# The causal mask of the diagonal score blocks: from identity matmuls to an in-place VectorE add, in a replanned transformer layer

## The chip, the cores and the metric

One Trainium2 chip, one core of it. The metric is the device time of one execution in microseconds (us); lower is better. The core has TensorE (PE: matmuls, and the weight loads ahead of them, PEld), VectorE (DVE), ScalarE (ACT), GpSimd (POOL) and SyncE (SP, which here only issues transfers).

## The reference

```python
x = L0_attn_x                                   # 8 x 512 x 512, float32
xn = layernorm(x)
qkv = xn @ Wqkv.T ; rotary positions on q and k # 16 heads of 32
scores = q k^T / sqrt(32) + mask                # mask: -inf above the diagonal
attn = softmax(scores) @ v ; a = attn @ WO.T
g = (xn @ gate_w.T) * gate_s ; u = (xn @ up_w.T) * up_s      # 1408 wide
f = ((silu(g) * u) @ down_w.T) * down_s
return x + a + f
```

## The kernel before

Everything is computed in float32 accuracy from pairs of float16 numbers, a high half (HI) and a low half (LO); a product of two such pairs is three matmuls (`TERMS`), or two where the low half of the inner weights is known to be zero, which is the case in this data (a flag read at run time chooses). So each value that goes into a matmul is first rounded by ScalarE (`..._hi`) and then subtracted by VectorE or GpSimd (`..._lo`).

The work goes batch by batch (8 of them), and in a batch over 4 groups of 4 heads. The steps of every engine stand in a fixed order, written out by hand as one text per engine (`FIRST_PE`, `BATCH_PE`, `FIRST_DVE`, ...): `FIRST_...` for batch 0, `BATCH_...` repeated for the others. A number -1 in it means the batch before, 1 and 2 later ones. Each engine waits in this order on semaphores; nothing is reordered at run time.

For one group `a` the scores come in three rounds `r`: the query tile 3 against all 512 keys (round 0, 128x512 a head); tile 2 against 384 keys and tile 0 against 128 (round 1); tile 1 against 256 keys (round 2). The four heads of a round fill the four PSUM banks of `ps_s`, the only such buffer: `scores` of a round waits until the exponentials of the round before have read it. A round runs as follows:

1. `scores` (PE, L516): 12 matmuls a query tile with 32 rows of the array each (4 heads, 3 terms), and then (L521) for each of the 4 heads and each query tile one 128x128 bfloat16 matmul of `ident_b` with `mask`, accumulated onto the diagonal block: it adds -1e30 above the diagonal. The last of them increments `scored`.
2. `max` (DVE): a maximum over the keys for each query tile (L734), then one small `tensor_scalar` (L737) turns maxima into the exponent's shift and increments `shift_done`.
3. `exp` (ACT, L870), two heads at a time, with the row sums as accumulator reads; `p_hi` (ACT, L883) and `p_lo` (DVE, L753) split the result; `turn_p` (SP) transposes both halves by DMA; `values` (PE, L538) multiplies by v into `ps_v`.

After round 2 of a group, `inverse` (DVE) takes the reciprocal of the sums in place (L744) and scales it by a constant into `inverse` (L746); `inverse_hi` (ACT, L889) and `inverse_lo` (POOL) spread it over the heads into the end of the low half that the last `turn_p` transposes; `join` (POOL) and `norm` (DVE, L759) apply it to `ps_v`, `a_hi` and `a_lo` split the result.

The other PE steps are `project_qk`, `project_v` (12 matmuls each, L483, L500), `gate` and `up` (8 each, L570, L582; 11 chunks a batch), `down0` and `down1` (L596, 12 and 10 matmuls, 4 token tiles a batch), `out` (L613, 12), and `turn_x` (L460, 4 transposes of normalised x). `ps_a` serves `turn_x`, `project_qk` and half of `project_v`; `ps_v` serves `values` and the other half; `ps_f0` and `ps_f1` serve gate, up, down and out. At the end of a batch, `project_v:1.1` waits for `norm:0.3`, and that for `values:0.3.2`.

Of the kernel before, what the change touches and what calls it, by code (L numbers as in the profile page):

```python
# [44 lines left out]
CONSTS = 7  # L45
# [42 lines left out]
    project_v:0.0 project_v:0.1 w_check:g3 w_check:d5 scores:0.0.0 project_v:0.2 w_check:g4 w_check:g5 project_v:0.3  # L88
    project_qk:0.1.0 w_check:g6 scores:0.0.1 w_check:g7 w_check:g8 w_check:g9 project_qk:0.1.1 w_check:g10
    scores:0.0.2 values:0.0.0 project_qk:0.2.0 w_check:d0 w_check:d1 w_check:d2 scores:0.1.0 project_qk:0.2.1  # L90
    w_check:d3 values:0.0.1 w_check:d4 turn_flag scores:0.1.1 known gate:0.0 up:0.0 values:0.0.2 project_qk:0.3.0
    gate:0.1 up:0.1 scores:0.1.2 values:0.1.0 project_qk:0.3.1 gate:0.2 up:0.2 turn_x:1.0 scores:0.2.0 gate:0.3
    values:0.1.1 up:0.3 gate:0.4 up:0.4 scores:0.2.1 gate:0.5 values:0.1.2 up:0.5 gate:0.6 up:0.6 gate:0.7 up:0.7
    scores:0.2.2 gate:0.8 values:0.2.0 up:0.8 gate:0.9 up:0.9 scores:0.3.0 gate:0.10 up:0.10 values:0.2.1 turn_x:1.1
    scores:0.3.1 down0:0.0 values:0.2.2 turn_x:1.2 down1:0.0 down0:0.1 turn_x:1.3 down1:0.1 down0:0.2 scores:0.3.2
    project_qk:1.0.0 values:0.3.0 down1:0.2 project_qk:1.0.1 values:0.3.1 down0:0.3 project_v:1.0 values:0.3.2
# [19 lines left out]
    rope_cos:0.2.1 w_lo:o0 flag rope_swap:0.2.1 w_lo:o1 max:0.1.1 p_lo:0.1.0.0 times_gate:0.0 p_lo:0.1.0.1
    times_up:0.0 norm:0.0 row rope_cos:0.3.0 rope_swap:0.3.0 times_gate:0.1 max:0.1.2 times_up:0.1 p_lo:0.1.1.0
    p_lo:0.1.1.1 rope_cos:0.3.1 rope_swap:0.3.1 times_gate:0.2 times_up:0.2 inverse:0.1 max:0.2.0 p_lo:0.1.2.0
    times_gate:0.3 p_lo:0.1.2.1 times_up:0.3 x_stats:1.2 times_gate:0.4 times_up:0.4 max:0.2.1 p_lo:0.2.0.0
    times_gate:0.5 times_up:0.5 norm:0.1 p_lo:0.2.0.1 times_gate:0.6 times_up:0.6 times_gate:0.7 times_up:0.7  # L120
    max:0.2.2 p_lo:0.2.1.0 times_gate:0.8 p_lo:0.2.1.1 times_up:0.8 inverse:0.2 times_gate:0.9 times_up:0.9
    max:0.3.0 p_lo:0.2.2.0 times_gate:0.10 x_lo:1.0 p_lo:0.2.2.1 times_up:0.10 x_lo:1.1 x_stats:1.3 max:0.3.1
    p_lo:0.3.0.0 p_lo:0.3.0.1 x_lo:1.2 norm:0.2 down_scale:0.0 x_stats:2.0 p_lo:0.3.1.0 down_scale:0.1 x_stats:2.1
    x_lo:1.3 p_lo:0.3.1.1 max:0.3.2 rope_cos:1.0.0 rope_swap:1.0.0 inverse:0.3 p_lo:0.3.2.0 down_scale:0.2
    p_lo:0.3.2.1 rope_cos:1.0.1 rope_swap:1.0.1 norm:0.3 v_lo:1.0 down_scale:0.3
"""
BATCH_DVE = """
    v_lo:0.1 max:0.0.0 v_lo:0.2 rope_cos:0.1.0 p_lo:0.0.0.0 max:0.0.1 rope_swap:0.1.0 p_lo:0.0.0.1 add_out:-1.0
    add_out:-1.1 v_lo:0.3 rope_cos:0.1.1 rope_swap:0.1.1 p_lo:0.0.1.0 max:0.0.2 p_lo:0.0.1.1 add_out:-1.2
    rope_cos:0.2.0 rope_swap:0.2.0 inverse:0.0 add_out:-1.3 max:0.1.0 p_lo:0.0.2.0 p_lo:0.0.2.1 times_gate:0.0  # L130
    rope_cos:0.2.1 rope_swap:0.2.1 times_up:0.0 p_lo:0.1.0.0 times_gate:0.1 max:0.1.1 p_lo:0.1.0.1 times_gate:0.2
    times_up:0.1 norm:0.0 rope_cos:0.3.0 rope_swap:0.3.0 times_up:0.2 max:0.1.2 p_lo:0.1.1.0 times_gate:0.3
    p_lo:0.1.1.1 times_up:0.3 rope_cos:0.3.1 rope_swap:0.3.1 inverse:0.1 times_gate:0.4 times_up:0.4 max:0.2.0
    p_lo:0.1.2.0 times_gate:0.5 p_lo:0.1.2.1 times_up:0.5 x_stats:1.2 times_gate:0.6 times_up:0.6 max:0.2.1
# [942 lines left out]
```

## Time and profile before

| | |
|---|---|
| median of 3 runs | 1133.45 us (1132.11 to 1133.5) |
| the profiled execution's own time | 1135.57 us |
| its span in the profile | 1133.8 us |
| busy: PE, DVE, ACT, POOL | 1030.3, 847.8, 692.4, 581.3 us |
| mean granted TensorE clock | 0.962 of full speed |

The busy times are unions over the span of each engine; PEld overlaps PE. Matmuls are pipelined, so the printed length of one (some 220 ns for 128 columns) is not what it adds to a row of them: what a step adds is read from one start to the next. In rows of the timeline the idle time before a group and what ended it stand in brackets; "issue" is a wait for nothing that the profile shows.

### The profile page before, as it was taken

To read this page: it belongs to the slowest core of one execution; us is meant where nothing else is said; L and a number is where in the kernel's file an instruction comes from. 1 tells how busy PE (TensorE), PEld (TensorE's weight loads), DVE (VectorE), ACT (ScalarE), POOL (GpSimd) and SP (SyncE) were. 2 spreads that over 40 slices of the span, in tenths; PEclk is the share of its full clock that TensorE was granted. 3 is DMA by queue.
4 is the path that set the end of the run, shared out by engine and by line. 5 is a ranking of instruction groups with operands and counts; after the bars stand their busy time and mean duration, and the time that the engine had idled before them with its cause. 6 is when DMAs were issued, how large, how long until landed. Compare 5 with 4: busy or idle time off the path is not lost.

```text
span 1133.8 us, 24979 instructions
## 1 busy us (share of the span) xinstructions
PE 1030.3 (91%) x9797; PEld 491.6 (43%) x9797; DVE 847.8 (75%) x1105; ACT 692.4 (61%) x1644; POOL 581.3 (51%) x483
## 2 busy tenths in 40 slices
...
GB/s 361 186 66 89 103 149 73 140 92 114 146 67 135 84 126 145 86 111 100 154 74 140 94 112 149 48 135 99 112 159 75 103 112 114 101 114 102 85 136 88
DMA packets 384854, 132.72 MB, mean 117 GB/s; under 512 B 368864, under 2 KB 368864, under 8 KB 384736
## 3 DMA queue, kind: packets, MB, share of 16 engines
...
## 4 chain that ended last, share of the span: by engine, by line
PE 61%; DVE 15%; DMA 10%; issue 8%; POOL 3%; SPq 1%; ACT 1%; DVEq 0%; POOLq 0%; ACTq 0%
PE ps_f L570 11%; PE ps_f L596 11%; PE ps_f L582 9%; PE ps_a L483 9%; DMA pT<-p_lo_s 9%; PE ps_f L613 7%; DVE p_lo_s L753 5%; PE ps_v L500 3%; PE ps_s L516 3%; PE ps_v L538 3%; DVE top L734 3%; PE ps_s L521 2%; DVE w_all L665 2%; PE ps_a L500 2%; DVE inner L770 2%
## 5 line engine op out<-in xcount | busy, mean ns | idle before, releaser
L870 ACT ACTIVATE probs<-ps_s,shift_p 128x384 f32<-128x384 f32 (+3 forms) x512 | 263.3, 527 | 135.1 <-DVE p_lo_s L753 85.6
L753 DVE TENSOR_TENSOR p_lo_s<-probs,p_hi_s 128x1024 f16<-128x1024 f32 (+1 forms) x192 | 238.8, 1259 | 21.9 <-DMA pT<-p_lo_s 20.9
L959 POOL TENSOR_TENSOR x_sin<-x_sin,rope_s 128x512 f32<-128x512 f32 x64 | 95.5, 1492 | 248.1 <-DVE x_sin L723 248.1
L734 DVE TENSOR_REDUCE top<-ps_s 128x4 f32<-128x2048 f32 (+3 forms) x128 | 187.3, 1484 | 17.0 <-PE ps_s L521 16.3
L483 PE MATMUL ps_a<-xT,w_all 128*128 128x512 f16 x768 | 182.2, 388 | 5.7 <-DVE x_sin L723 4.2
L570 PE MATMUL ps_f<-xT,w_all 128*128 128x512 f16 x704 | 168.3, 382 | 11.2 <-DVE inner L764 7.5
L992 POOL TENSOR_TENSOR hT<-inner,hT 128x512 f16<-128x512 f32 x88 | 108.6, 1234 | 123.1 <-ACT hT L909 122.5
L883 ACT ACTIVATE p_hi_s<-probs 128x1024 f16<-128x1024 f32 (+1 forms) x192 | 168.7, 915 | 0.9
L582 PE MATMUL ps_f<-xT,w_all 128*128 128x512 f16 x704 | 167.7, 381 | 0.4
L596 PE MATMUL ps_f<-w_all,hT 128*128 128x512 f16 x640 | 155.7, 397 | 0.4 <-POOL hT L992 0.4
L483 PEld LDWEIGHTS ps_a<-xT,w_all 128*128 128x128 f16 x768 | 74.3, 100 | 95.0 <-issue 7.1
L582 PEld LDWEIGHTS ps_f<-xT,w_all 128*128 128x128 f16 x704 | 67.8, 98 | 85.6 <-DVE inner L770 7.0
L870 ACT ACTIVATION_READ_ACCUMULATOR probs<-ps_s,shift_p 128x1 f32 x512 | 104.8, 205 | 0.0
L570 PEld LDWEIGHTS ps_f<-xT,w_all 128*128 128x128 f16 x704 | 65.3, 98 | 87.8 <-DVE inner L764 13.8
L964 POOL TENSOR_TENSOR x_cos<-x_cos,x_sin 128x512 f32<-128x512 f32 x64 | 97.4, 1522 | 3.7
L969 POOL TENSOR_TENSOR qkT<-x_cos,qkT 128x512 f16<-128x512 f32 x64 | 94.8, 1486 | 4.7 <-ACT qkT L857 4.7
L596 PEld LDWEIGHTS ps_f<-w_all,hT 128*128 128x128 f16 x640 | 62.3, 101 | 75.1 <-issue 13.8
L538 PE MATMUL ps_v<-pT,v 128*32 128x128 f16 x3840 | 74.5, 228 | 19.3 <-DMA pT<-p_lo_s 19.3
L516 PE MATMUL ps_s<-qkT 32*128 32x512 f16 (+3 forms) x1536 | 71.3, 302 | 22.0 <-ACT probs L870 22.0
L613 PE MATMUL ps_f<-w_all,aT 128*128 128x512 f16 x384 | 88.1, 384 | 3.0 <-POOL aT L987 3.0
L902 ACT ACTIVATE inner<-ps_f,smalls 128x512 f32<-128x512 f32 x88 | 60.2, 684 | 42.3 <-PE ps_f L570 41.6
L770 DVE SCALAR_TENSOR_TENSOR inner<-inner,smalls,ps_f 128x512 f32<-128x512 f32 x88 | 65.3, 742 | 23.0 <-PE ps_f L582 21.9
...
## 6 DMA issues: line engine op xcount, KB each, us to landing
...
pT<-p_hi_s SPq DMA_TRANSPOSE x96, 4.3
pT<-p_lo_s SPq DMA_TRANSPOSE x96, 4.4
...
```

Source lines behind the costliest of these rows:

```text
L483: last = nc.tensor.matmul(ps_a[:, :], mine, xT[:, xp, k, :], start=(k == 0 and (xp, wp) == TERMS[0]), stop=(k == KT - 1 and (xp, wp) == TE ...
L516: nc.tensor.matmul(ps_s[:, h, at:at + width], qkT[rows, par, 0, qp, i * P:(i + 1) * P], qkT[rows, par, 1, kp, 0:width], start=(n == 0 and ...
L538: last = nc.tensor.matmul(ps_v[h * HD:(h + 1) * HD, i, :], v[:, vp, j, g * P + h * HD:g * P + (h + 1) * HD], pT[:, n % 2, pp, (h * WIDTH[r ...
L570: last = nc.tensor.matmul(ps_f[0][:, :], weight(f"g{c}", wp)[:, k * P:(k + 1) * P], xT[:, xp, k, :], start=(k == 0 and (xp, wp) == inner_t ...
L582: last = nc.tensor.matmul(ps_f[1][:, :], weight(f"g{c}", wp)[:, (KT + k) * P:(KT + k + 1) * P], xT[:, xp, k, :], start=(k == 0 and (xp, wp ...
L596: last = nc.tensor.matmul(ps_f[t % 2][:, :], hT[:, t, hp, c, :], weight(f"d{c // 2}", wp)[:, c % 2 * DIM:(c % 2 + 1) * DIM], start=(c == 0 ...
L613: last = nc.tensor.matmul(ps_f[t % 2][:, :], aT[:, ap, g, t * P:(t + 1) * P], weight(f"o{g // 2}", wp)[:, g % 2 * DIM:(g % 2 + 1) * DIM], ...
L734: last = nc.vector.tensor_reduce(top[:, SLOT[i], :], ps_s[:, :, at:at + (i + 1) * P], AX.X, ALU.max)
L753: nc.vector.tensor_tensor(p_half(LO, r)[:, heads, :], probs[:, heads, 0:WIDTH[r]], p_half(HI, r)[:, heads, :], ALU.subtract).then_inc(p_lo, 1)
L870: last = nc.scalar.activation(probs[:, h, cols], ps_s[:, h, cols], ACT.Exp, bias=shift_p[:, SLOT[i], h:h + 1], scale=SCORE, accum_out=sums ...
L883: nc.scalar.activation(p_half(HI, r)[:, heads, :], probs[:, heads, 0:WIDTH[r]], ACT.Copy).then_inc(p_hi, 1)
L992: nc.gpsimd.tensor_tensor(hT[:, :, LO, c, :], inner[:, c % 2, :].rearrange("p (t q) -> p t q", t=TILES), hT[:, :, HI, c, :], ALU.subtract) ...
```

## The change

- `scores` loses the identity matmuls; the last score matmul of a query tile ends its accumulation and increments `scored`.
- `max` first adds `mask` to the diagonal block of all four heads with one `tensor_tensor` for each query tile (128x4x128 float32, PSUM to PSUM, in place), waits for it, and then takes the maxima. Its small `tensor_scalar` is gone.
- A new ScalarE step `shift_max` computes the shift from the maxima with an Identity activation (bias from a new constant `log_scale`).
- `inverse` is the reciprocal alone, and `inverse_hi` scales it in place on ScalarE before it spreads it.
- The order of all five engines is another one.

```diff
             def scores(a, r):
 ...
-                            nc.tensor.matmul(ps_s[:, h, at:at + width], qkT[rows, par, 0, qp, i * P:(i + 1) * P],
-                                             qkT[rows, par, 1, kp, 0:width], start=(n == 0 and (qp, kp) == TERMS[0]),
-                                             stop=False, skip_group_check=True)
-                for n, (i, at) in enumerate(ROUNDS[r]):
-                    for h in range(GH):
-                        last = nc.tensor.matmul(ps_s[:, h, at + i * P:at + (i + 1) * P], ident_b[:, :], mask[:, :],
-                                                start=False, stop=True, skip_group_check=True)
+                            last = nc.tensor.matmul(ps_s[:, h, at:at + width], qkT[rows, par, 0, qp, i * P:(i + 1) * P],
+                                                    qkT[rows, par, 1, kp, 0:width], start=(n == 0 and (qp, kp) == TERMS[0]),
+                                                    stop=(qp, kp) == TERMS[-1], skip_group_check=True)
                 last.then_inc(scored, 1)
 ...
             def maxima(a, r):
                 for i, at in ROUNDS[r]:
+                    diagonal = ps_s[:, :, at + i * P:at + (i + 1) * P]
+                    nc.vector.tensor_tensor(diagonal, diagonal, mask[:, :].rearrange("p (h k) -> p h k", h=1).broadcast_to(
+                        [P, GH, P]), ALU.add).then_inc(masked, 1)
+                dve.wait_ge(masked, TILES * a + sum(len(ROUNDS[k]) for k in range(r + 1)))
+                for i, at in ROUNDS[r]:
                     last = nc.vector.tensor_reduce(top[:, SLOT[i], :], ps_s[:, :, at:at + (i + 1) * P], AX.X, ALU.max)
                 last.then_inc(max_done, 1)
-                dve.wait_ge(max_done, n + 1)
-                nc.vector.tensor_scalar(shift_p[:, SLOTS[r], :], top[:, SLOTS[r], :], -SCORE,
-                                        float(np.log(P_SCALE)), ALU.mult, ALU.add).then_inc(shift_done, 1)
 
             def inverses(a):
 ...
-                nc.vector.reciprocal(sums[:, :, :], sums[:, :, :]).then_inc(inv_raw, 1)
-                dve.wait_ge(inv_raw, a + 1)
-                nc.vector.tensor_scalar(inverse[:, :, :], sums[:, :, :], I_SCALE, None, ALU.mult).then_inc(inv_done, 1)
+                nc.vector.reciprocal(inverse[:, :, :], sums[:, :, :]).then_inc(inv_done, 1)
 ...
+            def shift_max(a, r):
+                act.wait_ge(max_done, 3 * a + r + 1)
+                nc.scalar.activation(shift_p[:, SLOTS[r], :], top[:, SLOTS[r], :], ACT.Identity, bias=log_scale[:, 0:1],
+                                     scale=-SCORE).then_inc(shift_done, 1)
 ...
             def inverse_hi(a):
                 act.wait_ge(inv_done, a + 1)
+                nc.scalar.activation(inverse[:, :, :], inverse[:, :, :], ACT.Copy, scale=I_SCALE).then_inc(inv_scaled, 1)
+                act.wait_ge(inv_scaled, a + 1)
```

Of the orders, PE's for batches 1 to 7:

```diff
 BATCH_PE = """
-    scores:0.0.0 project_v:0.2 project_v:0.3 project_qk:0.1.0 scores:0.0.1 out:-1.0 out:-1.1 project_qk:0.1.1
-    out:-1.2 scores:0.0.2 project_qk:0.2.0 values:0.0.0 out:-1.3 scores:0.1.0 gate:0.0 project_qk:0.2.1 up:0.0
-    gate:0.1 up:0.1 scores:0.1.1 values:0.0.1 gate:0.2 values:0.0.2 project_qk:0.3.0 gate:0.3 up:0.2 scores:0.1.2
-    project_qk:0.3.1 up:0.3 gate:0.4 up:0.4 scores:0.2.0 gate:0.5 turn_x:1.0 up:0.5 values:0.1.0 gate:0.6 up:0.6
-    scores:0.2.1 gate:0.7 up:0.7 values:0.1.1 values:0.1.2 gate:0.8 up:0.8 gate:0.9 up:0.9 scores:0.2.2 gate:0.10
-    up:0.10 values:0.2.0 scores:0.3.0 turn_x:1.1 values:0.2.1 down0:0.0 down1:0.0 scores:0.3.1 down0:0.1 turn_x:1.2
-    values:0.2.2 down1:0.1 turn_x:1.3 down0:0.2 down1:0.2 project_qk:1.0.0 scores:0.3.2 down0:0.3 values:0.3.0
-    project_qk:1.0.1 values:0.3.1 down1:0.3 project_v:1.0 values:0.3.2 project_v:1.1
+    scores:0.0.0 down0:-1.3 values:-1.3.2 down1:-1.3 project_v:0.1 project_v:0.2 scores:0.0.1 project_v:0.3
+    project_qk:0.1.0 out:-1.0 project_qk:0.1.1 out:-1.1 scores:0.0.2 out:-1.2 project_qk:0.2.0 out:-1.3 scores:0.1.0
+    gate:0.0 up:0.0 project_qk:0.2.1 values:0.0.0 values:0.0.1 gate:0.1 scores:0.1.1 up:0.1 project_qk:0.3.0
+    values:0.0.2 gate:0.2 up:0.2 gate:0.3 up:0.3 project_qk:0.3.1 scores:0.1.2 gate:0.4 up:0.4 values:0.1.0 gate:0.5
+    up:0.5 scores:0.2.0 gate:0.6 up:0.6 turn_x:1.0 values:0.1.1 gate:0.7 up:0.7 scores:0.2.1 gate:0.8 values:0.1.2
+    up:0.8 gate:0.9 up:0.9 gate:0.10 scores:0.2.2 up:0.10 values:0.2.0 turn_x:1.1 scores:0.3.0 values:0.2.1
+    turn_x:1.2 turn_x:1.3 scores:0.3.1 project_qk:1.0.0 values:0.2.2 down0:0.0 down1:0.0 down0:0.1 project_qk:1.0.1
+    scores:0.3.2 values:0.3.0 down1:0.1 down0:0.2 project_v:1.0 values:0.3.1 down1:0.2
```

The orders of the others follow it. VectorE's between `max:0.2.2` and `max:0.3.1` becomes `p_lo:0.2.1.0 x_lo:1.0 p_lo:0.2.1.1 x_lo:1.1 inverse:0.2 x_stats:1.3 max:0.3.0 p_lo:0.2.2.0 p_lo:0.2.2.1 x_lo:1.2 times_gate:0.10 times_up:0.10 x_stats:2.0 x_lo:1.3`; ScalarE's from `shift_max:0.2.2` on becomes `h_hi:0.8 h_hi:0.9 exp:0.2.2.0 x_hi:1.1 exp:0.2.2.1 tanh:0.10 p_hi:0.2.2.0 p_hi:0.2.2.1 inverse_hi:0.2 normalise:1.2 normalise:1.3 shift_max:0.3.0 x_hi:1.2 exp:0.3.0.0 exp:0.3.0.1 x_hi:1.3`. On SyncE the `store` and `load_res` of tiles 2 and 3 move to the start of the next batch. GpSimd's `join`, `add_x` and `a_lo` of a batch's end do too.

## Rows read from the trace of the kernel before

**Rows 1.** The page: busy us and share of the span.

```profile
PE 1030.3 (91%) x9797; PEld 491.6 (43%) x9797; DVE 847.8 (75%) x1105; ACT 692.4 (61%) x1644; POOL 581.3 (51%) x483
```

**Rows 2.** The page: chain that ended last, by engine.

```profile
PE 61%; DVE 15%; DMA 10%; issue 8%; POOL 3%; SPq 1%; ACT 1%; DVEq 0%; POOLq 0%; ACTq 0%
```

**Rows 3.** The chain in order of time: start us, us, what.

```profile
606.16 0.44 PE ps_s L516 x12
...
609.52 0.78 PE ps_v L538 x48
...
614.09 1.73 PE ps_f L570 x8
615.81 2.59 PE ps_a L483 x12
...
623.58 0.77 PE ps_s L516 x24
```

**Rows 4.** Timeline: first scores of batches 1 and 7.

```profile
189.29 0.82 PE L516 MATMUL ps_s<-qkT 32*128 32x512 f16 x12
...
989.75 0.83 PE L516 MATMUL ps_s<-qkT 32*128 32x512 f16 x12
```

**Rows 5.** Windows: length, busy us by engine (x instructions), granted clock, DMA share, GB/s.

```profile
640.00:660.00 20.00, 19.23 (x238) 9.31 (x237) 18.73 (x26) 14.69 (x34) 12.95 (x10) 1.00 0.48 90
```

**Rows 6.** Timeline of PE at a round 0: start, us, instructions.

```profile
585.55 0.83 PE L516 MATMUL ps_s<-qkT 32*128 32x512 f16 x12
586.31 0.40 PE L521 MATMUL ps_s<-mask,ident_b 128*128 128x128 bf16 x4
586.55 2.75 PE L500 MATMUL ps_a<-w_all,xT 128*128 128x512 f16 x12
```

**Rows 7.** VectorE's groups by shape: busy us, mean ns, idle before.

```profile
L753 DVE TENSOR_TENSOR p_lo_s<-probs,p_hi_s 128x512 f16<-128x512 f32 x64 | 68.5, 1097 | 3.2 <-DMA pT<-p_lo_s 2.6 <-ACT p_hi_s L883 0.6
...
L716 DVE TENSOR_TENSOR x_cos<-ps_a,rope_s 128x512 f32<-128x512 f32 x64 | 43.8, 684 | 48.3 <-PE ps_a L483 45.0 <-POOL qkT L969 3.1
...
L737 DVE TENSOR_SCALAR shift_p<-top 128x4 f32<-128x4 f32 x64 | 34.7, 542 | 2.2
...
L746 DVE TENSOR_SCALAR inverse<-sums 128x16 f32<-128x16 f32 x32 | 22.3, 698 | 1.1
```

**Rows 8.** All 96 of L737: ns, shortest/median/longest.

```profile
L737 DVE TENSOR_SCALAR shift_p<-top x96: 169/363/1120, 44.0 to 1104.7; 128x4 f32<-128x4 f32 x64, 128x8 f32<-128x8 f32 x32
```

**Rows 9.** ScalarE's smallest activation, in its groups by shape.

```profile
L914 ACT ACTIVATE lo_any<-smalls 128x1 f32<-128x1 f32 x1 | 0.2, 203 | 0.2 <-POOL minus L1010 0.2
```

**Rows 10.** Timeline of all engines from scores 2.2 to scores 3.1, batch 4.

```profile
666.04 0.51 PE L516 MATMUL ps_s<-qkT 32*128 32x256 f16 x12
...
668.11 1.16 POOL L992 TENSOR_TENSOR hT<-inner,hT 128x512 f16<-128x512 f32 x1 [1.25 <-ACT hT L909]
668.17 1.12 DVE L737 TENSOR_SCALAR shift_p<-top 128x4 f32<-128x4 f32 x1
...
673.77 0.83 PE L516 MATMUL ps_s<-qkT 32*128 32x512 f16 x12 [2.66 <-ACT probs L870]
...
675.18 2.29 DVE L734 TENSOR_REDUCE top<-ps_s 128x4 f32<-128x2048 f32 x1 [0.32 <-PE ps_s L521]
...
677.12 1.47 PE L538 MATMUL ps_v<-pT,v 128*32 128x128 f16 x48 [1.03 <-DMA pT<-p_lo_s]
...
678.39 0.69 ACT L870 ACTIVATE probs<-ps_s,shift_p 128x512 f32<-128x512 f32 x1 [0.70 <-DVE p_lo_s L753]
...
678.52 5.87 PE L596 MATMUL ps_f<-w_all,hT 128*128 128x512 f16 x20
...
684.76 0.83 PE L516 MATMUL ps_s<-qkT 32*128 32x384 f16 x24
```

**Rows 11.** Timeline of PE at the turn of batches 4 and 5.

```profile
714.74 0.52 PE L538 MATMUL ps_v<-pT,v 128*32 128x128 f16 x24 [2.07 <-DMA pT<-p_lo_s]
716.67 3.60 PE L500 MATMUL ps_v<-w_all,xT 128*128 128x512 f16 x8 [1.42 <-DVE rows L759]
```

More of the change, by code:

```diff
@@ L87 @@
     turn_x:0.0 turn_x:0.1 turn_x:0.2 turn_x:0.3 project_qk:0.0.0 w_check:g0 project_qk:0.0.1 w_check:g1 w_check:g2
[L88 to L96, printed above, removed]
@@ L97 @@
-    down1:0.3 project_v:1.1
+    project_v:0.0 project_v:0.1 project_v:0.2 scores:0.0.0 project_v:0.3 w_check:g5 w_check:g4 w_check:d5 w_check:g3
+    w_check:g6 project_qk:0.1.0 w_check:g7 scores:0.0.1 w_check:g8 w_check:g9 w_check:g10 project_qk:0.1.1
+    w_check:d0 scores:0.0.2 values:0.0.0 project_qk:0.2.0 w_check:d1 w_check:d2 scores:0.1.0 w_check:d3
+    project_qk:0.2.1 values:0.0.1 w_check:d4 turn_flag scores:0.1.1 known gate:0.0 values:0.0.2 up:0.0
+    project_qk:0.3.0 gate:0.1 up:0.1 scores:0.1.2 values:0.1.0 gate:0.2 project_qk:0.3.1 up:0.2 scores:0.2.0
@@ L98 @@
+    gate:0.3 values:0.1.1 up:0.3 gate:0.4 up:0.4 scores:0.2.1 turn_x:1.0 gate:0.5 values:0.1.2 up:0.5 gate:0.6
+    up:0.6 gate:0.7 up:0.7 values:0.2.0 gate:0.8 up:0.8 scores:0.2.2 gate:0.9 up:0.9 gate:0.10 scores:0.3.0 up:0.10
+    values:0.2.1 turn_x:1.1 scores:0.3.1 values:0.2.2 turn_x:1.2 down0:0.0 down1:0.0 turn_x:1.3 down0:0.1
+    project_qk:1.0.0 values:0.3.0 scores:0.3.2 down1:0.1 project_qk:1.0.1 down0:0.2 project_v:1.0 values:0.3.1
+    down1:0.2
 """
 BATCH_PE = """
-    scores:0.0.0 project_v:0.2 project_v:0.3 project_qk:0.1.0 scores:0.0.1 out:-1.0 out:-1.1 project_qk:0.1.1
@@ L116 @@
[L116 to L125, printed above, removed]
+    rope_swap:0.0.1 w_lo:p3 w_lo:g3 v_lo:0.0 w_lo:d5 w_lo:g4 v_lo:0.1 w_lo:g5 max:0.0.0 w_lo:g6 v_lo:0.2 v_lo:0.3
@@ new lines @@
+    times_up:0.1 row times_gate:0.2 rope_cos:0.3.1 inverse:0.1 times_up:0.2 max:0.2.0 p_lo:0.1.2.0 times_gate:0.3
+    p_lo:0.1.2.1 times_up:0.3 rope_swap:0.3.1 times_gate:0.4 times_up:0.4 max:0.2.1 times_gate:0.5 times_up:0.5
+    p_lo:0.2.0.0 p_lo:0.2.0.1 times_gate:0.6 x_stats:1.2 times_up:0.6 norm:0.1 times_gate:0.7 p_lo:0.2.1.0
+    times_up:0.7 times_gate:0.8 times_up:0.8 max:0.2.2 p_lo:0.2.1.1 times_gate:0.9 times_up:0.9 inverse:0.2
+    max:0.3.0 x_lo:1.0 p_lo:0.2.2.0 p_lo:0.2.2.1 x_lo:1.1 times_gate:0.10 times_up:0.10 x_stats:1.3 max:0.3.1
@@ L126 @@
+    p_lo:0.3.0.0 x_lo:1.2 p_lo:0.3.0.1 norm:0.2 down_scale:0.0 x_lo:1.3 x_stats:2.0 p_lo:0.3.1.0 rope_cos:1.0.0
+    rope_swap:1.0.0 max:0.3.2 p_lo:0.3.1.1 down_scale:0.1 x_stats:2.1 rope_cos:1.0.1 rope_swap:1.0.1 inverse:0.3
+    p_lo:0.3.2.0 p_lo:0.3.2.1
 """
 BATCH_DVE = """
-    v_lo:0.1 max:0.0.0 v_lo:0.2 rope_cos:0.1.0 p_lo:0.0.0.0 max:0.0.1 rope_swap:0.1.0 p_lo:0.0.0.1 add_out:-1.0
-    add_out:-1.1 v_lo:0.3 rope_cos:0.1.1 rope_swap:0.1.1 p_lo:0.0.1.0 max:0.0.2 p_lo:0.0.1.1 add_out:-1.2
@@ L130 @@
[L130 to L134, printed above, removed]
```

130 lines of the change are left out of this document (73 added, 57 removed).

## The prediction

> **What bounds the kernel now.** I read the page's busy times first. TensorE is busy for 1030 of 1134 us, VectorE for 848, ScalarE for 692 [rows 1]. The chain that ended last then says whether that busy time is also the path: 61% of it is TensorE, 15% VectorE, 10% transfers, 8% issue [rows 2]. So TensorE sets the pace over most of the span, with breaks.
>
> Next, the price of each PE step, from the chain in order of time: 12 matmuls of a projection take 2.59 us, 8 of gate or up 1.73, 48 of values 0.78, the scores of a round 0.77 (0.44 in round 2) [rows 3]. With `down0` and `out` as 12 matmuls (2.59), `down1` as 10 (2.16), the four transposes of `turn_x` at 0.44 and rounds 1 and 2 of values at 1.12 and 0.45, a batch is 16 x 2.59 + 22 x 1.73 + 4 x 4.75 + 4 x 0.44 + 4 x 2.36 (values) + 4 x 1.98 (scores) + 4 x 0.94 (mask, below) = 121.4 us. The batches start 133.4 us apart: (989.75 - 189.29) / 6 [rows 4]. So a batch loses 12.0 us to waiting and to matmuls at less than full clock.
>
> Where it loses them shows in two stretches. From scores 2.2 to scores 3.1 the timeline gives 684.76 - 666.04 = 18.7 us for 12.2 us of PE steps, a loss of 6.5 [rows 10]: PE waits 2.66 us for the exponentials of round 2.2 and 1.03 for a transpose; then the values take 1.47 us instead of 0.78, and 20 matmuls 5.87 us instead of some 4.5. These last two, some 2.0 us, are work at the lower of TensorE's two clocks (1.2 instead of 2.4 GHz), right behind the waits. The turn of the batch takes most of the rest, 133.4 - 121.4 - 6.5 = 5.5 us: PE waits 2.07 us for the last transpose and 1.42 for the norm that lets `project_v:1.1` into `ps_v` [rows 11], and again runs slowly behind it (8 matmuls in 3.60 us).
>
> The Trainium skill says the same of such waits (TensorE: Matmul & The Clock Gate, "HAM oscillation"): an array that waits on data goes cold and pays for it in the work after. The trace agrees, with the 5.87 us above, and so I charge 2.0 us to any stretch with several us of waiting, from the row.
>
> **What goes from TensorE.** Four mask matmuls stand between starts at 586.31 and 586.55, so 0.24 us, not the 0.40 that their row prints [rows 6]; eight I take at 0.46. A group has 0.24 + 0.46 + 0.24 = 0.94 us, 32 groups 30.1 us. The bounds: the printed 0.40 for four would make 512 x 0.1 = 51, and the columns alone (512 x 128 at 2.4 GHz) 27. I take 30, or 3.8 us a batch, because the row is start to start.
>
> The Trainium skill ("TensorEngine Tiling (Array Packing)", Key Properties) has a rule that speaks against a full gain: a change of tiling mode drains the array. In the row, the 12 score matmuls start 0.76 us before the mask, and carry that drain; it would stay, ahead of whatever comes next, so by the rule the gain is 30 us and not the 51 of the printed lengths, as the trace says too.
>
> **What comes to VectorE.** 128 adds of 128x512 float32 elements, PSUM to PSUM. There is none in the trace. The nearest, with one input in PSUM and one in SBUF, takes 684 ns, the dearest of this size 1097 [rows 7]. I exclude less than 0.6, since the row of 684 has the same number of elements. I take 0.68, since the 1097 reads both inputs from SBUF. That is 87 us (to 140). Away go 64 shifts at 542 ns, 32 at about their median of 363 and 32 scalings at 698: 34.7 + 11.6 + 22.3 = 68.6 us [rows 7, 8]. Net +19 us, VectorE at 867.
>
> But those small instructions are dear only because they wait: at 668.17 one takes 1.12 us and ends with the GpSimd instruction that began at 668.11 and took 1.16 [rows 10]; the shortest take 0.17 [rows 8]. The Trainium skill names the cause (GPSIMD Engine Reference, Key points): GpSimd shares its SBUF interfaces with VectorE instructions in a 2-port mode or with two SBUF inputs. By that rule the wait may pass on to the `p_lo` behind it, which has two SBUF inputs. As a mechanism of this kernel: only 128 x 0.17 = 22 us go, and VectorE's net is +65, 913 us of some 1110, or 82%. Still below TensorE's 90%. In the tightest window VectorE is busy for 18.73 of 20 us and TensorE for 19.23 [rows 5]; a group (33 us) gets +0.6 us net, or +2.0 by the other bound, and both fit into the 20% that VectorE has free over a batch. So I cost VectorE's load at nothing in itself; if that cover is gone, it costs what exceeds it.
>
> **What comes to ScalarE.** 96 shifts and 32 scalings at about 0.2 us [rows 9], 27 us, to 719 of 1110: covered. The shift waits where `exp` waited anyway, so nothing new queues behind it but two `p_hi`. The scaling adds 0.25 us ahead of `inverse_hi`, which has waited for a transpose until now.
>
> **The round's loop.** From `scores` to the first exponential a round 0 changes by -0.24 (mask) + 0.65 (add) - 0.17 to 0.54 (shift on VectorE) + 0.3 (shift on ScalarE): +0.2 to +0.5 us; round 1 (two adds) +0.9; round 2 like round 0. This counts only where PE waits for `ps_s`. Between consecutive scores the new order has 8 us or more of PE steps (9.3 to 15.1 before most of them), with two exceptions, side by side: 3.4 us between 2.2 and 3.0 (`up:0.10 values:0.2.0 turn_x:1.1`) and 2.8 between 3.0 and 3.1 (`values:0.2.1`, two `turn_x`). Before, these had 4.9 and 7.3, because `down0:0.0` and `down1:0.0` stood there.
>
> What these rounds need: round 2.2 took 673.77 - 666.04 = 7.7 us [rows 10]; with the 1.12 us shift gone and the add in, 7.3. Round 3.0 needs 0.77 (scores), 0.65 (add), 2.3 (maximum, 675.18), 0.3 (shift), 0.5 (`x_hi:1.2` ahead of it, a 128x512 activation like the exponential), 2.9 (four exponentials, from 678.39 on) and some 0.6 of VectorE's work ahead of `max:0.3.0`: 8.0. Then `project_qk:1.0.0` waits for `x_lo:1.3`, at the end of seven VectorE steps behind that maximum: 0.9. Sum 16.2 us for 6.2 us of PE steps: 10.0 lost, and 2.0 of low clock: 12.0, against 6.5 before. **+5.5 us a batch.**
>
> **The turn.** `values:-1.3.2` now stands behind `scores:0.0.0` and `down0:-1.3`, `project_v:0.1` behind `down1:-1.3`. The last transpose was 2.07 us late and the norm 1.42 behind it; 0.77 + 2.59 us of PE work now cover the first, 2.16 the second. Of the 5.5 us, about 1 stays (small waits in the gate and up steps). **-4.5 us a batch.** The stores and residual loads moved behind it are off PE's path: `out:-1.0` stands 15 us later.
>
> **Sum.** -3.8 + 5.5 - 4.5 = -2.8 us a batch, eight of them (start and tail taken as one) -22 us. Profiled: 1135.57 - 22 = 1113.6; that execution lay 2.1 us above the median, so 1111 us for the median, -2.0%.
>
> **The rivals.**
> - *The order is better than my walk.* If rounds 2.2 to 3.1 lose only the 6.5 us of before, a batch gains 3.8 + 4.5 = 8.3 us; seven turns and 30 us give 1133 - 61 = 1072 at the extreme, and about 1088 if half of it comes. For it: the walk adds every step in series, and an order that opens a larger break must close others. Against: 2.8 us of PE work cannot cover an 8 us round. Chance 0.23.
> - *Break-even.* The loop takes 2.8 us more than I say, 19.0 us from 2.2 to 3.1, as the 18.7 of before: 1133 us. Also the case in which the mask matmuls were covered. Chance 0.09.
> - *Slower: the single score buffer becomes the bound.* Place: scores 2.2 to 3.1. It decides from 19.0 us on. If GpSimd holds VectorE's `p_lo` in both rounds (1.0 us each), as the shared interface allows, and the adds cost 1.1 us, the stretch takes 16.2 + 2.0 + 0.8 + 1.5 for `x_lo` behind it = 20.5 us: +1.5 a batch, 1145 us. For it: VectorE is now in the middle of the loop twice. Against: 18.7 us of before already hold such waits. Chance 0.15.
>
> **The numbers.** My forecast, 1098 to 1123, has 0.53. The range reaches to 1085 and 1137, which leaves out half of the first rival and most of the last. A measurement of this kernel tells 0.2% (2.3 us) from no change. Faster: 0.53 + 0.23, and a little of break-even; slower: 0.15. Changes of both signs are in it, so the likeliest case's own range stands above.
>
> **What the profile would show.** PE busy near 990 to 1000 us, no L521, 512 instructions fewer. VectorE between 860 and 915, the add at 0.68 us. Between scores 2.2 and 3.1 some 16 us, with 3 to 4 us of waiting ahead of scores 3.0 and about 5 ahead of 3.1, and a low clock behind it. No wait of PE for a transpose or for the norm at the turn. Batches 130.6 us apart. Wrong would make it: an add far above 0.7 us, waits of gate and up for VectorE that grow to several us a batch, or a break elsewhere in the new order that I have not walked through.

## The result and the profile after

The changed kernel is slower: 1148.45 us median (1146.73 to 1152.3) against 1132.78 us for the kernel before on the same chip, a ratio of 1.016 (95% interval 1.012 to 1.020). The prediction was 1111 us, 1085 to 1137.

The page of the changed kernel, span 1145.3 us: busy time and chain by engine, to be laid beside [rows 1, 2].

```profile
PE 1008.8 (88%) x9285; PEld 466.5 (41%) x9285; DVE 895.2 (78%) x1105; ACT 724.3 (63%) x1772; POOL 551.5 (48%) x484
...
PE 62%; DVE 19%; issue 9%; DMA 4%; ACT 3%; POOL 1%; SPq 0%; DVEq 0%; ACTq 0%; POOLq 0%
```

TensorE has 512 instructions less, and VectorE's share of the chain has gone from 15% to 19%. The span grew while TensorE's busy time fell by 21 us: it waits more. (Its busy time was forecast near 990 to 1000 us; work at the lower clock is in the 1008.8.)

VectorE's and ScalarE's groups by shape, after; the first and the last two have no row before, the second and third answer to the `p_lo` rows [rows 7].

```profile
L737 DVE TENSOR_TENSOR ps_s<-ps_s,mask 128x512 f32<-128x512 f32 x128 | 85.9, 694 | 49.5 <-PE ps_s L522 48.4
...
L755 DVE TENSOR_TENSOR p_lo_s<-probs,p_hi_s 128x1024 f16<-128x1024 f32 x128 | 186.1, 1474 | 17.4 <-DMA pT<-p_lo_s 12.1 <-ACT p_hi_s L890 5.3
...
L755 DVE TENSOR_TENSOR p_lo_s<-probs,p_hi_s 128x512 f16<-128x512 f32 x64 | 74.1, 1184 | 4.2 <-ACT p_hi_s L890 2.4 <-DMA pT<-p_lo_s 1.7
...
L863 ACT ACTIVATE shift_p<-top,log_scale 128x4 f32<-128x4 f32 x64 | 18.8, 294 | 42.3 <-DVE top L741 41.8
...
L894 ACT ACTIVATE inverse<-inverse 128x16 f32<-128x16 f32 x32 | 6.7, 210 | 0.0
```

The add takes 694 ns. The small instructions are off VectorE, but `p_lo` has lengthened (its 128x1024 form took 1340 ns before).

The timeline of PE from scores 2.2 to the end of `project_qk:1.0.0`, batch 4, answers to [rows 10]; the first scores of batches 1 and 7 to [rows 4].

```profile
187.59 0.83 PE L522 MATMUL ps_s<-qkT 32*128 32x512 f16 x12
...
547.31 0.51 PE L522 MATMUL ps_s<-qkT 32*128 32x256 f16 x12
547.75 1.90 PE L584 MATMUL ps_f<-xT,w_all 128*128 128x512 f16 x8
549.58 0.85 PE L540 MATMUL ps_v<-pT,v 128*32 128x128 f16 x48
551.71 0.63 PE L466 MATMUL ps_a<-ident,x_in 128*128 128x128 f32 x4 [1.27 <-DVE xT L708]
554.61 0.83 PE L522 MATMUL ps_s<-qkT 32*128 32x512 f16 x12 [2.28 <-ACT probs L877]
558.17 1.47 PE L540 MATMUL ps_v<-pT,v 128*32 128x128 f16 x48 [2.73 <-DMA pT<-p_lo_s]
559.58 1.12 PE L466 MATMUL ps_a<-ident,x_in 128*128 128x128 f32 x4
562.20 1.09 PE L466 MATMUL ps_a<-ident,x_in 128*128 128x128 f32 x4 [1.50 <-DVE xT L708]
564.06 1.47 PE L522 MATMUL ps_s<-qkT 32*128 32x384 f16 x24 [0.77 <-ACT probs L877]
565.45 4.72 PE L489 MATMUL ps_a<-xT,w_all 128*128 128x512 f16 x12
...
995.54 0.83 PE L522 MATMUL ps_s<-qkT 32*128 32x512 f16 x12
```

Batches are now 134.7 us apart, (995.54 - 187.59) / 6, against 133.4. From scores 2.2 to 3.1 go 16.75 us, and everything from 558.17 on runs at or near the lower clock: the granted clock is 0.50 until `project_qk` and 0.57 in it, and its 12 matmuls take 4.72 us instead of 2.6.

What TensorE waited for, after and then before (total us, times, longest):

```profile
PE ps_s L522 <- ACT probs L877: 33.2, 17, 3.9
PE ps_f L572 <- DVE inner L766: 23.9, 24, 1.5
PE ps_a L466 <- DVE xT L708: 22.6, 16, 1.7
PE ps_v L540 <- DMA pT<-p_lo_s: 20.2, 11, 2.7
```

```profile
PE ps_s L516 <- ACT probs L870: 22.0, 9, 2.7
PE ps_v L538 <- DMA pT<-p_lo_s: 19.3, 15, 4.2
...
PE ps_v L500 <- DVE rows L759: 8.5, 6, 1.4
PE ps_f L570 <- DVE inner L764: 7.5, 17, 1.1
PE ps_a L460 <- DVE xT L706: 5.5, 4, 1.7
```

The wait for the norm at the turn has gone, as predicted. The gate's wait for VectorE has grown from 7.5 to 23.9 us.

To compare many kernels I use one account throughout. Between the starts of two consecutive `scores`, the PE steps in the order text have a price [rows 3]; the time between the starts less that price is lost, to waits or to the low clock. Means of batches 1 to 6, us a batch ("old order" is that of before, "new" that of the change):

| kernel | work | lost 0.0-1.1 | 1.1-2.2 | 2.2-3.1 | 3.1-3.2 | turn | lost, sum | period |
|---|---|---|---|---|---|---|---|---|
| before | 121.4 | 0.5 | 1.3 | 6.2 | 0.2 | 3.9 | 12.0 | 133.4 |
| after | 117.6 | 0.2 | 4.1 | 10.6 | 2.4 | -0.1 | 17.0 | 134.7 |
| e4: no mask, old order | 117.6 | 1.5 | 3.6 | 7.3 | 0.2 | 3.5 | 16.0 | 133.7 |
| e10: add only, old order | 117.6 | 2.5 | 5.5 | 7.1 | 0.4 | 4.2 | 19.7 | 137.3 |
| e1: all edits, old order | 117.6 | 1.6 | 3.4 | 6.9 | 0.2 | 3.2 | 15.3 | 132.9 |
| e5: small ones on ScalarE, old order | 121.4 | 0.4 | 0.2 | 3.3 | 0.2 | 2.7 | 6.9 | 128.2 |
| e6: as e5, no mask | 117.6 | 0.5 | 1.0 | 5.7 | 0.2 | 3.4 | 10.9 | 128.5 |
| e12: as e5, extra VectorE work | 121.4 | 0.5 | 2.5 | 6.0 | 0.2 | 2.7 | 11.9 | 133.2 |
| e2: code of before, new order | 121.4 | 0.1 | 1.7 | 9.9 | 2.3 | 0.0 | 14.0 | 135.4 |
| e11: as after, mask on TensorE | 121.4 | 0.1 | 1.4 | 9.2 | 2.6 | 0.0 | 13.3 | 134.7 |
| e3: as after, no mask | 117.6 | 0.2 | 1.4 | 10.1 | 2.6 | -0.1 | 14.1 | 131.8 |

The first two rows say where the time went: 3.8 us of work gone and 4.0 us saved at the turn, against 4.4 more in 2.2-3.1, 2.2 in 3.1-3.2 (the late `project_qk`), and 2.8 in 1.1-2.2, the stretch of gate and up. The last row, against "after", is the changed kernel without its adds: of the 2.9 us a batch that the adds cost there, 2.7 fall into 1.1-2.2.

### The profile page after: what moved, and what is told of

It is laid out like the page before. It is cut to its first block, busy times and chain, and to the rows that moved or that the text cites. A ratio compares the mean times of both kernels' runs of the same rounds, so it can differ in the third digit from the quotient of the medians.

```text
span 1145.3 us, 24084 instructions
## 1 busy us (share of the span) xinstructions
PE 1008.8 (88%) x9285; PEld 466.5 (41%) x9285; DVE 895.2 (78%) x1105; ACT 724.3 (63%) x1772; POOL 551.5 (48%) x484
## 4 chain that ended last, share of the span: by engine, by line
PE 62%; DVE 19%; issue 9%; DMA 4%; ACT 3%; POOL 1%; SPq 0%; DVEq 0%; ACTq 0%; POOLq 0%
PE ps_a L489 13%; PE ps_f L598 11%; PE ps_f L572 10%; PE ps_f L615 7%; PE ps_f L584 7%; DVE p_lo_s L755 7%; PE ps_s L522 5%; DVE ps_s L737 3%; PE ps_v L506 3%; DMA pT<-p_lo_s 3%; PE ps_a L506 3%; PE ps_v L540 3%; DVE top L741 3%; ACT probs L877 2%; DVE inner L766 2%
## 5 line engine op out<-in xcount | busy, mean ns | idle before, releaser
L755 DVE TENSOR_TENSOR p_lo_s<-probs,p_hi_s 128x1024 f16<-128x1024 f32 (+1 forms) x192 | 260.1, 1377 | 21.6 <-DMA pT<-p_lo_s 13.8
L970 POOL TENSOR_TENSOR x_sin<-x_sin,rope_s 128x512 f32<-128x512 f32 x64 | 82.1, 1283 | 244.9 <-DVE x_sin L725 244.9
L489 PE MATMUL ps_a<-xT,w_all 128*128 128x512 f16 x768 | 193.6, 406 | 4.3 <-DVE x_sin L725 2.9
L572 PE MATMUL ps_f<-xT,w_all 128*128 128x512 f16 x704 | 168.8, 383 | 29.1 <-DVE inner L766 23.9
L1003 POOL TENSOR_TENSOR hT<-inner,hT 128x512 f16<-128x512 f32 x88 | 116.2, 1325 | 116.1 <-ACT hT L918 115.6
L598 PE MATMUL ps_f<-w_all,hT 128*128 128x512 f16 x640 | 149.5, 383 | 0.0
L737 DVE TENSOR_TENSOR ps_s<-ps_s,mask 128x512 f32<-128x512 f32 x128 | 85.9, 694 | 49.5 <-PE ps_s L522 48.4
L489 PEld LDWEIGHTS ps_a<-xT,w_all 128*128 128x128 f16 x768 | 78.4, 103 | 107.0 <-issue 22.2
L522 PE MATMUL ps_s<-qkT 32*128 32x512 f16 (+3 forms) x1536 | 78.4, 326 | 33.4 <-ACT probs L877 33.2
L980 POOL TENSOR_TENSOR qkT<-x_cos,qkT 128x512 f16<-128x512 f32 x64 | 82.5, 1295 | 16.7 <-ACT qkT L859 16.7
L975 POOL TENSOR_TENSOR x_cos<-x_cos,x_sin 128x512 f32<-128x512 f32 x64 | 84.8, 1325 | 4.4
## 6 DMA issues: line engine op xcount, KB each, us to landing
w_all<-w_dram SPq DMA_DIRECT2D x23, 512.0 KB, 12.9
```

Of the source, the lines that this page charges most:

```text
L489: last = nc.tensor.matmul(ps_a[:, :], mine, xT[:, xp, k, :], start=(k == 0 and (xp, wp) == TERMS[0]), stop=(k == KT - 1 and (xp, wp) == TE ...
L522: last = nc.tensor.matmul(ps_s[:, h, at:at + width], qkT[rows, par, 0, qp, i * P:(i + 1) * P], qkT[rows, par, 1, kp, 0:width], start=(n == ...
L572: last = nc.tensor.matmul(ps_f[0][:, :], weight(f"g{c}", wp)[:, k * P:(k + 1) * P], xT[:, xp, k, :], start=(k == 0 and (xp, wp) == inner_t ...
L598: last = nc.tensor.matmul(ps_f[t % 2][:, :], hT[:, t, hp, c, :], weight(f"d{c // 2}", wp)[:, c % 2 * DIM:(c % 2 + 1) * DIM], start=(c == 0 ...
L737: nc.vector.tensor_tensor(diagonal, diagonal, mask[:, :].rearrange("p (h k) -> p h k", h=1).broadcast_to([P, GH, P]), ALU.add).then_inc(ma ...
L755: nc.vector.tensor_tensor(p_half(LO, r)[:, heads, :], probs[:, heads, 0:WIDTH[r]], p_half(HI, r)[:, heads, :], ALU.subtract).then_inc(p_lo, 1)
```

## The experiments

Two theories stood at first: that the new order was the harm, or the add. Each ratio is to the kernel before, on the same chip in the same call, with its 95% interval.

**e1.** The changed kernel's code, every order text of before, and `shift_max` ahead of the round's first `exp`:

```diff
 BATCH_ACT = """            # the text of before, and
-    ... exp:0.0.0.0 exp:0.0.0.1 ...
+    ... shift_max:0.0.0 exp:0.0.0.0 exp:0.0.0.1 ...
```

> All edits of the change (mask added by VectorE, shift and scaling on ScalarE), but every engine in the order of before; the new ScalarE step stands directly ahead of the first exponential of its round. Theory 'the order': the edits give back nearly all of TensorE's 30 us, and a few us go again because each round's loop is 0.2 to 0.9 us longer where TensorE waits for it: 1105 to 1112 us against 1133. Theory 'the add': VectorE's 128 adds in the middle of the score loop cost more than TensorE saves, whatever the order: 1133 us or more, up to the 1148 of the changed kernel.

Measured: 1.011 (1.009 to 1.013), 1140.8 us. The edits alone, in the order they were not planned for, already lose. The order cannot be the whole cause: on top of the edits it costs 0.5% (1.016 against 1.011). What it costs without the adds, e2 and e11 tell.

**e2.** The code of before in the changed kernel's order, `shift_max` dropped.

```diff
-BATCH_PE = """ scores:0.0.0 project_v:0.2 ...          # and the others: texts of before
+BATCH_PE = """ scores:0.0.0 down0:-1.3 values:-1.3.2 ...   # texts of after
```

> The code of before (mask matmuls, shift and scaling on VectorE) in the changed kernel's order. Theory 'the order': the order alone costs what the changed kernel lost and hid, so it is slower than both, 1160 to 1180 us. Theory 'the add': without the adds the new order is the better one, at or below 1133 us.

Measured: 1.018 (1.016 to 1.020), 1149.2 us. The new order is worse by itself as well; both expectations miss, the first in size.

**e3 and e4.** No mask at all, in the new and in the old order.

```diff
-                    nc.vector.tensor_tensor(diagonal, diagonal, mask[:, :]..., ALU.add).then_inc(masked, 1)      # e3
-                        last = nc.tensor.matmul(ps_s[:, h, at + i * P:at + (i + 1) * P], ident_b[:, :], mask[:, :], ...)   # e4
```

> The changed kernel without any mask (no add and no matmul; scores above the diagonal stay in, so the softmax runs over all loaded keys). Prices the adds in the new order. Theory 'the order': only the adds on the two tight rounds and some in the gate and up stretch count, about 2 us a batch, 1128 to 1138 us. Theory 'the add': most of the 87 us of adds shows, 1110 us or less.

> The kernel before without any mask (no mask matmuls, all else as before). Prices the 512 mask matmuls where they stood. If the start-to-start reading of 0.94 us a group is right and TensorE sets the pace, 1103 us, give or take 5; if they were covered by waits, 1125 us or more.

Measured: e3 0.990 (0.988 to 0.992), so the adds cost the changed kernel 2.6% of before, some 29 us; the time, 1119.0 us, lies between the two expectations. e4 1.005 (1.003 to 1.007), 1136.0 us: without its 512 mask matmuls the kernel before is not faster but a little slower. What I had called TensorE's pace gave nothing back. The account shows it: 3.8 us of work less, 4.0 us lost more: 1.0 in 0.0-1.1, 2.3 in 1.1-2.2 and 1.1 in 2.2-3.1, less 0.4 at the turn. TensorE's waits in e4:

```profile
PE ps_s L516 <- ACT probs L866: 24.4, 11, 2.9
PE ps_v L534 <- DMA pT<-p_lo_s: 21.3, 16, 4.7
PE ps_f L566 <- DVE inner L760: 21.2, 36, 3.1
```

The last is 21.2 us instead of 7.5. New theory: VectorE's fixed order, with its waits for GpSimd and for transposes, paces the stretch of gate and up; TensorE was only level with it.

**e5 and e6.** The small instructions on ScalarE, old order, mask on TensorE (e5) or none (e6).

```diff
# e5 against the kernel before
-                nc.vector.tensor_scalar(shift_p[:, SLOTS[r], :], top[:, SLOTS[r], :], -SCORE, ...)
-                nc.vector.tensor_scalar(inverse[:, :, :], sums[:, :, :], I_SCALE, None, ALU.mult)
+                nc.scalar.activation(shift_p[:, SLOTS[r], :], top[:, SLOTS[r], :], ACT.Identity, ...)
+                nc.scalar.activation(inverse[:, :, :], inverse[:, :, :], ACT.Copy, scale=I_SCALE)
```

> Order and mask matmuls of before; only the shift and the scaling of the inverse sums move to ScalarE, so VectorE loses 128 small instructions (22 us of their own, 68 us with their waits). Theory 'VectorE's queue': where gate, up and the score rounds overlap, VectorE's order with its waits sets the pace and TensorE has slack, which is why taking 30 us from TensorE gave nothing; then this kernel gains 0.5 to 2%, 1107 to 1124 us against 1129. Theory 'TensorE': no gain beyond 0.3%.

> As the kernel with the small instructions on ScalarE, but without any mask. Theory 'VectorE's queue': TensorE's 30 us are worth little more here than in the order of before, 0 to 10 us below the kernel with the mask matmuls. Theory 'TensorE': 20 to 30 us below it.

Measured: e5 0.980 (0.975 to 0.985), 1103.8 us: this half of the change, alone, beats both kernels. e6 0.976 (0.972 to 0.980), some 5 us below e5, which by these intervals is not clear of nothing. Here are e5's busy times on its page, and then the row of the long `p_lo` among its VectorE groups by shape:

```profile
PE 1012.6 (92%) x9797; PEld 486.8 (44%) x9797; DVE 797.8 (72%) x977; ACT 719.5 (65%) x1772; POOL 587.5 (53%) x484
```

```profile
L753 DVE TENSOR_TENSOR p_lo_s<-probs,p_hi_s 128x1024 f16<-128x1024 f32 x128 | 187.2, 1473 | 15.6 <-DMA pT<-p_lo_s 15.6
```

Of the 68 us of small instructions, VectorE's busy time lost 50 (847.8 to 797.8), and the 128 long `p_lo` took 17 back (170.2 to 187.2). The wait of gate for VectorE fell from 7.5 to 2.1 us, and the period by 5.2 us. Of these 5.2, 2.9 lie in 2.2-3.1, where round 2.2 of batch 4 took 6.59 us instead of 7.73, 1.1 in 1.1-2.2 and 1.2 at the turn. So the edit did two things at once, it unloaded VectorE and it shortened the way from the maximum to the exponentials; how much of the 2.0% is which was not tested apart.

**e9 and e14.** Every mask matmul issued twice, on the kernel before and on e5.

```diff
+                for again in range(2):
                     for n, (i, at) in enumerate(ROUNDS[r]):
```

> The kernel before with its mask matmuls issued twice (the mask is -2e30 then), so 30 us more for TensorE and nothing else. Theory 'TensorE': 1155 to 1162 us. Theory 'VectorE's queue': part of it lies in waits, 1135 to 1150 us.

> The best kernel so far with its mask matmuls issued twice: 30 us more for TensorE where VectorE has been relieved. If TensorE now sets the pace, 25 to 32 us more, 1.003 to 1.009 of before; if both queues still share it, 10 to 20 us.

Measured: e9 1.022 (1.017 to 1.026), 24 us more; between both expectations. e14 1.004 (1.000 to 1.008), so 2.4% of before, 27 us, above e5. TensorE's time is not free in either kernel: of 30 us added, 24 and 27 show (give or take 5 and 7). Only taking all of them away shows nothing in this order.

**e10.** The add on VectorE, the small instructions there too, old order.

```diff
+                    nc.vector.tensor_tensor(diagonal, diagonal, mask[:, :]..., ALU.add).then_inc(masked, 1)
-                        last = nc.tensor.matmul(ps_s[:, h, at + i * P:...], ident_b[:, :], mask[:, :], ...)
```

> Order of before; the mask is added by VectorE, but the shift and the scaling stay on VectorE, 87 us more for it and 30 less for TensorE. Against the kernel without a mask in the same order (1136 us) it shows what the adds cost. Theory 'VectorE's queue': a third to a half of the 87 us shows, 1160 to 1180 us. Theory 'TensorE': under 15 us, 1136 to 1150 us.

Measured: 1.039 (1.035 to 1.042). The adds cost 1.0387 - 1.0052 = 3.4% here, and 1.0111 - 0.9757 = 3.5% with the small ones on ScalarE: some 38 to 40 us for 86 us of adds, twice the same.

**e11.** The changed kernel with its mask back on TensorE.

```diff
-                    nc.vector.tensor_tensor(diagonal, diagonal, mask[:, :]..., ALU.add).then_inc(masked, 1)
+                        last = nc.tensor.matmul(ps_s[:, h, at + i * P:...], ident_b[:, :], mask[:, :], ...)
```

> The changed kernel with the mask back on TensorE (order and ScalarE steps of the change kept). If the add is the whole harm, this one lies where the kernel with the small instructions on ScalarE in the old order lies, 0.980 of before; if the new order costs 0.5 to 1.8% on its own, 0.985 to 0.998.

Measured: 1.006 (1.002 to 1.009), above both expectations. It differs from e5 in the order alone: the order costs 2.5% there. (It costs 0.5% with the adds, 1.4% without a mask, 1.8% with the old code.) And e3 is e11 without its mask matmuls: 0.990 against 1.006, 1.5% or some 17 us, and 2.9 us a batch of the 3.8 of work. So in the new order taking TensorE's work away does shorten the time; in the old one, with all of them gone, it did not.

**e12 and e13.** 128 extra VectorE instructions of the adds' size on e5, behind the maximum or ahead of it.

```diff
+                for i, at in ROUNDS[r]:          # behind max_done (e12); ahead of the maximum, which waits (e13)
+                    nc.vector.tensor_reduce(spare[:, SLOT[i], :], rope_s[:, 0, :]..., AX.X, ALU.max).then_inc(masked, 1)
```

> The best kernel so far (mask on TensorE, small instructions on ScalarE, old order; 0.980 of before) with 128 more VectorE instructions of 128x512 elements (a maximum over a constant, into a spare tile), each behind the round's maximum, when `max_done` has been signalled: the load of the adds without their place in the score loop. Theory 'load': as dear as the adds, 30 us or more, 1.007 or above. Theory 'place in the loop': under 10 us, below 0.989.

> The same 128 extra instructions, but where the adds stand: ahead of the maximum, which waits for them. Both theories: 1.01 to 1.02, some 35 us above the kernel without them, as the adds cost there. The gap to the kernel with them behind the maximum is what the place in the loop is worth.

Measured: e12 1.009 (1.005 to 1.013), e13 1.014 (1.006 to 1.021), against 0.980. The instruction took 674 and 680 ns:

```profile
L743 DVE TENSOR_REDUCE spare<-rope_s 128x4 f32<-128x512 f32 x128 | 83.7, 674 | 0.0
```

```profile
L740 DVE TENSOR_REDUCE spare<-rope_s 128x4 f32<-128x512 f32 x128 | 84.5, 680 | 20.5 <-PE ps_s L527 20.2
```

So 2.9% comes without the maximum waiting for the extra instructions; that it waits (e13) adds 0.5%, give or take 0.9, which is not told from nothing. Behind the maximum is not outside the score loop, though: the exponentials also wait for VectorE's `p_lo`, to have `probs` free, and the extra instruction stands ahead of it. ScalarE's wait for `p_lo`, in e5 and in e12:

```profile
ACT probs L875 <- DVE p_lo_s L753: 47.4, 58, 1.9
```

```profile
ACT probs L879 <- DVE p_lo_s L757: 95.7, 88, 2.7
```

Round 2.2 of batch 4 takes 7.66 us in e12 against 6.59 in e5. So the load acts wherever VectorE's fixed order is waited for, in the score loop through `p_lo` and in the stretch of gate and up (2.5 us lost instead of 0.2, and 6.0 instead of 3.3 in 2.2-3.1, part of it by the lower clock); it does not need the place ahead of the maximum.

**e15, e16 and e17.** What stayed open was where the 30 us go that e4 and e6 take from TensorE. One stretch differed most between e5 and e6: scores 3.0 to 3.1, batches 1 to 6 (length, PE busy (x), granted clock, DMA share, GB/s), first e5, then e6.

```profile
274.36:282.88 8.52, 7.42 (x90) 1.00 0.81 162
401.63:410.65 9.02, 7.43 (x92) 1.00 0.84 168
...
sum 53.43, PE 44.54; mean PE 7.42
```

```profile
274.85:284.70 9.85, 8.44 (x86) 0.83 0.78 155
400.41:410.86 10.45, 8.58 (x87) 0.84 0.75 152
...
sum 65.46, PE 53.42; mean PE 8.90
```

Four matmuls fewer, and 12 us more in six batches, at a granted clock of 0.70 to 0.84. Hence e15 and e16, on e5:

```diff
+                        if (a % GROUPS, r) >= (2, 2):     # e15; e16: < (2, 2); e17: no condition
                             last = nc.tensor.matmul(ps_s[:, h, at + i * P:...], ident_b[:, :], mask[:, :], ...)
```

> Mask on TensorE and small instructions on ScalarE in the old order, but mask matmuls only in the last four score rounds of each batch (2.2, 3.0, 3.1, 3.2); the other rounds run unmasked, 22 us less for TensorE. Theory 'the clock pays it back': the late rounds keep the full clock (1.00 between scores 3.0 and 3.1) and most of the 22 us shows, 0.960 to 0.967 of before. Theory 'waits all over': as the kernel without any mask, 0.975 to 0.980.

> The reverse: mask matmuls in all rounds but the last four of a batch, 9 us less for TensorE than with all. Theory 'the clock pays it back': the clock falls to 0.7 to 0.85 between scores 3.0 and 3.1, 1.5 to 2 us a batch, so no gain or a loss, 0.980 to 0.990 of before. Theory 'waits all over': 0.975 to 0.979.

> All mask matmuls, small instructions on ScalarE, old order, once more beside the two others: 0.980 of before again, 0.976 to 0.984.

Measured: e15 0.964 (0.960 to 0.968), 1091.3 us; e16 0.987 (0.982 to 0.991), 1114.4 us; e17 0.980 (0.974 to 0.987), 1105.7 us. The same windows, e15 and then e16:

```profile
399.12:408.08 8.96, 7.42 (x90) 1.00 0.85 170
...
sum 53.78, PE 44.57; mean PE 7.43
```

```profile
400.28:411.44 11.16, 9.74 (x86) 0.69 0.70 143
...
sum 66.51, PE 55.18; mean PE 9.20
```

In e5's family, some 21 us taken from TensorE (rounds 0.0 to 2.1, 2.6 us a batch) in the early rounds give 1.6% (18 us); some 9 us taken in the late rounds (1.2 a batch) cost 0.65% (7 us), because TensorE falls to its lower clock there. The 0.65% alone is not clear of nothing (give or take 0.8), but e6 against e15, which also differ by the late rounds' mask matmuls alone, says the same with 1.2% (0.976 against 0.964). The clock is not wholly steady: e17 is e5 run again, and one of its six batches fell to 0.85:

```profile
656.57:667.82 11.25, 9.10 (x92) 0.85 0.82 140
```

## Why the prediction was wrong, point by point

Four kernels in the new order lead from the kernel before to the changed one, one step each. In us of some 1130, from the ratios (each step give or take up to 5 us):

| step | kernels | predicted | measured |
|---|---|---|---|
| the new order, code of before | before to e2 | +8 | +20 |
| small instructions to ScalarE | e2 to e11 | 0 | -14 |
| mask matmuls taken away | e11 to e3 | -30 | -17 |
| adds on VectorE | e3 to after | 0 | +29 |
| sum | | -22 | +18 |

The prediction's walk of the order holds parts of the second and fourth step (a shift less, an add more in each round), so the split of its column is rough. In the old order the same steps come out otherwise (-2.0% in e5, then -0.4% to e6, +3.5% to e1, +0.5% for the order), but the adds are the largest loss both ways.

- **"So I cost VectorE's load at nothing in itself."** The failed step. The price of the add was right (0.68 taken, 0.694 measured), also VectorE's busy time (860 to 915 expected, 895). But the 20% that VectorE has free over a batch is not free where the adds fall. In four pairs of kernels (after and e3, e10 and e4, e1 and e6, e12 and e5), some 86 us of VectorE work cost 29 to 40 us, and e12 shows that the maximum need not wait for it. In the new order 2.7 of the 2.9 us a batch fall in the stretch of gate and up, where the prediction charged the adds nothing. The window that I read as cover, 18.73 of 20 us busy [rows 5], lies in this stretch, and was the row that spoke against it: VectorE was nearly as full as TensorE there. What of its idle is waits for transposes, with a single buffer for the low halves, was not tested apart.
- **"I take 30, or 3.8 us a batch."** Right as TensorE's work (where little waits, a round is shorter by just its price: from scores 0.0 to 0.1 8.89 us before, 8.64 in e4, means of batches 1 to 6), too much as time, and the order decides how much: some 17 us in the new order (e11 to e3), nothing in the old (e4). 61% of the chain on TensorE [rows 2] does not say that less TensorE work shortens the span. In the old order another queue was level with it, and its waits took the place of the work (gate's wait for VectorE 21.2 us in e4, 7.5 before).
- **The rule on the shared interfaces (the Trainium skill, GPSIMD Engine Reference, Key points)** was weighed and set aside as harmless. The trace agrees with it in e5: 68 us removed, 50 saved. The other side I did not see at all: moving these instructions is worth 2.0% of the span, some 22 us (e5), the one part of the change that gained in both orders (1.2% from e2 to e11). I credited it with nothing.
- **The stretch 2.2 to 3.1.** Right for round 2.2, which takes 7.3 us as predicted (554.61 - 547.31). Round 3.0 takes 9.45 instead of 8.0, and by ScalarE's queue, which the walk had left out but for `x_hi:1.2`. Waits of `turn_x` (1.27 ahead of scores 3.0, 1.50 behind it) and of the values show in PE's rows, but scores 3.1 waited last for the exponentials:

```profile
556.42 2.29 DVE L741 TENSOR_REDUCE top<-ps_s 128x4 f32<-128x2048 f32 x1
...
558.12 0.63 ACT L898 ACTIVATE p_lo_s<-inverse 128x512 f16<-128x512 f32 x1 [1.93 <-DMA pT<-p_lo_s]
...
558.66 1.50 ACT L836 ACTIVATE x_in<-x_in,norms 128x512 f32<-128x512 f32 x2
...
560.07 0.28 ACT L863 ACTIVATE shift_p<-top,log_scale 128x4 f32<-128x4 f32 x1
...
560.73 0.60 ACT L846 ACTIVATE xT<-ps_a 128x512 f16<-128x512 f32 x1 [0.38 <-PE ps_a L466]
...
561.22 0.68 ACT L877 ACTIVATE probs<-ps_s,shift_p 128x512 f32<-128x512 f32 x1
```

The maximum ends at 558.71, but `shift_max` starts at 560.07, behind `inverse_hi`, which had waited for a transpose, and two `normalise`: 1.4 us. `x_hi:1.2` then waits 0.38 us for `turn_x`. The 0.9 us that `project_qk` was to wait for `x_lo:1.3` does not show. The low clock behind cost more than the 2.0 us charged: `project_qk` alone lost 2.1. Lost in 2.2 to 3.2: 6.4 before, 12.9 after, +6.5 against the +5.5 of the prediction. By e2 most of this is the order (12.2 lost there).
- **The turn.** Right: -4.0 us a batch against -4.5.
- **The stretch of gate and up.** Taken as unchanged, it lost 2.8 us more a batch, 2.7 of it by the adds (e3), two thirds of the miss of 4 us a batch (-2.8 predicted, +1.25 measured). The first batch, too: its adds cost 4 to 5 us (first scores of batch 1 at 193.79 in e1, 189.31 in e6). The prediction had named the sign itself, waits of gate and up for VectorE that grow by several us a batch: they grew by 16.4 us, 2 a batch.
- **The rivals.** The slower one gave 1145 us, near the measured time, by the place in the score loop deciding from 19.0 us on. The stretch took 16.75, so that mechanism was not it: the adds did their harm ahead of it, from 1.1 to 2.2. That the number is near is chance.
